# Second transformer layer: where VectorE and TensorE place the residual, the statistics and the normalizations between attention and feed-forward

## The edit

- VectorE: the next batch's statistics "L1a" of group 1 are taken out of combine and put behind normalized("L1b", 0); both normalizations "L1a" come behind hT_ffn(0). The residual of group 1 comes behind the first product of hidden(0, "ab"), and its statistics "L1b" behind all of hidden(0, "ab"), just ahead of normalized("L1b", 1).
- TensorE: h3_transposed(0) comes one step k of the outputs sooner; the residual transposes of group 1 come behind the first column block of first_layer(0).
- The attention outputs of the groups go to banks 7 and 2 instead of 2 and 3, and the feed-forward jobs in the other banks wait for group 0's output alone.
- The remainder of product 1 of (0, "ab") is made by GpSimd instead of VectorE; GpSimd's order of the powers changes.
- In (0, "h1"), column block 2 is rounded by VectorE (a copy) and no longer by a second GELU of ScalarE.

```diff
--- before.py
+++ after.py
@@ -383,7 +383,9 @@
         dve_comb = Spans(sem("dve_comb"))
         dve_hT = Events(sem("dve_hT"), [("ffn", 0), ("ffn", 1)])
         dve_hTa = Spans(sem("dve_hTa"))
-        dve_split = Events(sem("dve_split"), [(g, p, c) for g, p in hidden_order for c in cs])
+        POOL_SPLIT = (0, "ab", 1)
+        dve_split = Events(sem("dve_split"), [(g, p, c) for g, p in hidden_order for c in cs if (g, p, c) != POOL_SPLIT])
+        pool_split = Events(sem("pool_split"), [POOL_SPLIT])
         dve_res = Events(sem("dve_res"), [(p, g) for p in "AF" for g in gs2])
         dve_max = Events(sem("dve_max"), ts)
         dve_rec = Events(sem("dve_rec"), ts)
@@ -417,6 +419,11 @@
         ffn_outs = [j for o in ffn_order for j in ffn_jobs(*o)]
         FFN_BANKS = 6
 
+        OUT_BANKS = (7, 2)
+
+        def split_done(job, b):
+            return (pool_split if job == POOL_SPLIT else dve_split).now(job, b)
+
         def ffn_bank(*job):
             return 2 + (ffn_outs.index(job) + 1) % FFN_BANKS
 
@@ -435,6 +442,9 @@
 
         GATES, RANKS, COUNTS = slice(0, T * E), slice(T * E, 2 * T * E), slice(2 * T * E, 2 * T * E + E)
         L1_PARTS = [(fab, 0, 1024), (fh1, 1024, 2048), (fh2, 3072, 2048), (fy, 5120, 512)]
+
+        def act_rounds(g, part):
+            return ACT_HI[:1] if (g, part) == (0, "h1") else ACT_HI
 
         def hset(s):
             return hid[:, s] if s < 2 else hidc[:, 0]
@@ -701,10 +711,14 @@
                 if more:
                     gather(b + 1, places[2 * (T - 3):])
                 if more:
-                    for g in gs2:
-                        rstd1("L1a", g, b + 1)
-                for g in gs2:
-                    rstd1("L1b", g, b)
+                    rstd1("L1a", 0, b + 1)
+                rstd1("L1b", 0, b)
+                if more:
+                    rstd1("L1a", 1, b + 1)
+                pool.wait_ge(*act_hi.now((0, 1), b))
+                gp.tensor_tensor(hid[:, sets[0, "ab"], 1, 1, :], ring[:, 3, :], f(hid[:, sets[0, "ab"], 1, 0, :]), ALU.subtract)\
+                    .then_inc(*pool_split.raise_(POOL_SPLIT))
+                rstd1("L1b", 1, b)
                 if more:
 
                     pool.wait_ge(*dve_split.now((1, "ab", HC - 1), b))
@@ -924,10 +938,10 @@
                             rounded_product(c)
                     else:
 
-                        act.wait_ge(*dve_split.now({(0, "h1"): (0, "ab", 2 + c // 2), (0, "h2"): (1, "ab", 2 + c // 2),
+                        act.wait_ge(*split_done({(0, "h1"): (0, "ab", 2 + c // 2), (0, "h2"): (1, "ab", 2 + c // 2),
                                                     (1, "h1"): (0, "h2", c), (1, "h2"): (1, "h1", c)}[g, part], b))
                         s = HC * (2 if part == "h1" else 3) + c
-                        if c in ACT_HI:
+                        if c in act_rounds(g, part):
                             if c == 0 and (g, part) in set_free:
                                 act.wait_ge(*set_free[g, part][0].now(set_free[g, part][1], b))
                             sc.activation(ring[:, c, :], ps[:, ffn_bank(g, part, c), :], ACT.Gelu, scale=fs[:, s:s + 1])
@@ -1001,7 +1015,7 @@
                     act.wait_ge(*pe_fin.now(("O", g), b))
                     if g == 0:
                         act.wait_ge(*pe_res.before(("F", 1), b))
-                    from_psum(2 + g, tmp[:, g, :], act_y, ("A", g), ACT.Identity, scale=col(GA1, b), bias=col(GABO, b))
+                    from_psum(OUT_BANKS[g], tmp[:, g, :], act_y, ("A", g), ACT.Identity, scale=col(GA1, b), bias=col(GABO, b))
                     if g == 0:
                         load_table(ACT.Silu)
                         act.wait_ge(*pe_res.now(("h3T", 0), b))
@@ -1452,7 +1466,7 @@
                     rests(j - REST_FROM)
 
 
-            def combine(b, s):
+            def combine(b, s, measured=True):
                 own, t_, n = b, span_at(s, b), len(span(s, b))
                 dve.wait_ge(*act_y0.now(s, b))
                 for t in span(s, b):
@@ -1464,8 +1478,9 @@
                     dve.wait_ge(out_stored[b % 2][s], 16 * (b // 2))
                 v.tensor_tensor(xb[:, b % 2, t_, :], yb[:, 0, t_, :], xa[:, b, t_, :], ALU.add)\
                     .then_inc(*dve_comb.raise_(s))
-                dve.wait_ge(*dve_comb.now(s, b))
-                stats_of("L1a", s, b)
+                if measured:
+                    dve.wait_ge(*dve_comb.now(s, b))
+                    stats_of("L1a", s, b)
 
             def norm_tiles(k, g, b):
                 return span(g, b) if k == "L1a" else range(g * GT, (g + 1) * GT)
@@ -1488,9 +1503,10 @@
                 dve.wait_ge(*pe_res.now((p, g), b))
                 v.tensor_tensor(x_, x_, ps[:, bank, :].rearrange("p (t d) -> p t d", t=GT), ALU.add)\
                     .then_inc(*dve_res.raise_((p, g)))
-                if p == "A":
-                    dve.wait_ge(*dve_res.now((p, g), b))
-                    stats_of("L1b", g, b)
+
+            def residual_stats(g, b):
+                dve.wait_ge(*dve_res.now(("A", g), b))
+                stats_of("L1b", g, b)
 
             def hT_attn(s, b):
                 bank, g, tok = hT_place(s, b)
@@ -1543,27 +1559,30 @@
                         .then_inc(*dve_split.raise_((g, part, c)))
 
                 def product_remainder(c):
-                    dve.wait_ge(*act_hi.now((g, c), b))
-                    remainder(c, 2 * (c % 2) + 1)
+                    if (g, part, c) != POOL_SPLIT:
+                        dve.wait_ge(*act_hi.now((g, c), b))
+                        remainder(c, 2 * (c % 2) + 1)
 
                 for c in cs:
                     dve.wait_ge(*act_ffn.now((g, part, c), b))
                     if part == "ab":
                         dve.wait_ge(*pe_ffn.now((g, "b", c), b))
                         if c >= 2:
-                            dve.wait_ge(*dve_split.now((g, part, c - 2), b))
+                            dve.wait_ge(*split_done((g, part, c - 2), b))
                         elif g:
                             dve.wait_ge(*dve_split.now((0, "h1", 2 * c + 1), b))
                         slot = 2 * (c % 2) + 1
                         v.scalar_tensor_tensor(ring[:, slot, :], ps[:, ffn_bank(g, "b", c), :],
                                                fs[:, HC + c:HC + c + 1], ring[:, slot - 1, :], ALU.mult, ALU.mult)\
                             .then_inc(*dve_prod.raise_((g, c)))
+                        if c == 0 and midway:
+                            midway()
                         if c:
                             product_remainder(c - 1)
                         if c == HC - 1:
                             product_remainder(c)
                     else:
-                        if c in ACT_HI:
+                        if c in act_rounds(g, part):
                             remainder(c, c)
                         else:
                             split(b, dst[:, c, 0, :], dst[:, c, 1, :], ring[:, c, :], dve_split, (g, part, c))
@@ -1637,18 +1656,21 @@
                                                ALU.mult)
                     last.then_inc(*dve_c.raise_(j))
                 if more:
-                    for g in gs2:
-                        combine(b + 1, g)
+                    combine(b + 1, 0)
+                    combine(b + 1, 1, measured=False)
                 residual("A", 0, 1, b)
-                if more:
-                    normalized("L1a", 0, b + 1)
+                residual_stats(0, b)
                 normalized("L1b", 0, b)
                 if more:
-                    normalized("L1a", 1, b + 1)
+                    dve.wait_ge(*dve_comb.now(1, b + 1))
+                    stats_of("L1a", 1, b + 1)
                 hT_ffn(0, b)
-                residual("A", 1, 1, b)
-
-                hidden(0, "ab", b)
+                if more:
+                    for g in gs2:
+                        normalized("L1a", g, b + 1)
+
+                hidden(0, "ab", b, lambda: residual("A", 1, 1, b))
+                residual_stats(1, b)
                 normalized("L1b", 1, b)
                 hidden(0, "h1", b, lambda: hT_ffn(1, b))
                 hidden(1, "ab", b)
@@ -1951,7 +1973,7 @@
                 for k in ks:
                     if g == 0 and k % 2 == 0:
                         pe.wait_ge(*dve_c.now(k // 2, b))
-                    last_ = te.matmul(ps[:, 2 + g, :], cmat[:, k, :], attnT[:, k, g * GW:(g + 1) * GW],
+                    last_ = te.matmul(ps[:, OUT_BANKS[g], :], cmat[:, k, :], attnT[:, k, g * GW:(g + 1) * GW],
                                       start=k == 0, stop=k == AC - 1)
                 if AC - 1 in ks:
                     last_.then_inc(*pe_fin.raise_(("O", g)))
@@ -1971,15 +1993,17 @@
             def bank_read(job, b):
                 i = ffn_outs.index(job)
                 if i < FFN_BANKS:
-                    return act_y.now(("A", 1), b)
+                    return act_y.now(("A", int(ffn_bank(*job) == OUT_BANKS[1])), b)
```

(13 more changed lines are left out.)

## The program it belongs to

```python
h = _layernorm(x) * (1 + ca) + sa
x = x + ga * anchor_attention(h)          # 16 heads, 64 anchors; ends in out @ W_out.T + b_out
h = _layernorm(x) * (1 + cb) + sb
# feed-forward: ternary weights (-1, 0, 1), one scale for each output column
u = silu(tlin(h, w1_w, w1_s)) * tlin(h, w2_w, w2_s)      # 128 -> 512
u = gelu(tlin(u, h1_w, h1_s), approximate=False)         # 512 -> 512
u = gelu(tlin(u, h2_w, h2_s), approximate=False)         # 512 -> 512
x = x + gb * tlin(u, w3_w, w3_s)                         # 512 -> 128
```

## The kernel as it stood

| | |
|---|---|
| median of 3 runs | 799.2 us (797.95, 803.1, 799.2) |
| the profiled execution, its own time | 797.21 us |
| span in the profile, 9620 instructions | 795.5 us |
| TensorE matmul (PE) busy | 644.7 us (81%) |
| TensorE weight load (PEld) busy | 476.2 us (60%) |
| VectorE (DVE) busy | 564.8 us (71%) |
| ScalarE (ACT) busy | 401.0 us (50%) |
| GpSimd (POOL) busy | 268.4 us (34%) |
| mean granted clock of TensorE | 0.917 |

### Profiler output for the unedited kernel

How to read it: one execution, slowest core, us unless ns; L and a number is a source line. 1 busy time by engine, 2 the same in 40 slices (tenths; PEclk the granted TensorE clock), 3 DMA queues, 4 the chain that set the end, 5 groups by cost and what they waited for, 6 DMA issues and landing times.

```text
span 795.5 us, 9620 instructions
## 1 busy us (share of the span) xinstructions
PE 644.7 (81%) x2985; PEld 476.2 (60%) x2985; DVE 564.8 (71%) x1446; ACT 401.0 (50%) x698; POOL 268.4 (34%) x225
## 2 busy tenths in 40 slices
PE   5775454019999999478889999989999889999897
PEld 2665354017888888345547856567666468665575
DVE  4984666546987773699686688777686876883663
ACT  3742313317777774234348545367444376452573
POOL 6455627700000002659621237504077202142100
PEclk9977855559999998699999999999999999999999
DMA  6441147577779861100000000000010000000000
GB/s 207 133 176 36 41 175 284 207 251 234 265 259 318 294 225 55 30 17 24 24 0 1 7 33 21 20 1 8 15 32 21 7 1 1 27 1 1 0 1 28
DMA packets 25779, 69.26 MB, mean 87 GB/s; under 512 B 5296, under 2 KB 8384, under 8 KB 24384
## 3 DMA queue, kind: packets, MB, share of 16 engines
q1 hardware_dynamic: 21632, 60.24, 22.2%
q0 software_dynamic: 4096, 8.40, 3.4%
HBM read 46.46 MB, written 22.16 MB: 86 GB/s over the span
## 4 chain that ended last, share of the span: by engine, by line
PE 55%; DVE 21%; issue 8%; POOL 5%; ACT 4%; DMA 3%; another core or an unknown queue 2%; SPq 2%; DVEq 0%; ACTq 0%; POOLq 0%
PE ps L1679 14%; PE ps L1681 8%; PE ps L1675 7%; PE ps L1683 6%; PE ps L1682 6%; PE ps L1936 5%; DVE stats L1054 3%; PE ps L1954 2%; PE ps L2099 2%; POOL yb L650 2%; DVE ring L1558 2%; POOL misc L693 1%; PE ps L1924 1%; DMA raw<-in_w 1%
## 5 line engine op out<-in xcount | busy, mean ns | idle before, releaser
L650 POOL DMA_INDIRECT yb<-y_by_expert,ypos x64 | 68.3, 1067 | 169.0 <-DMA y_by_expert<-ysb 152.7
L1679 PE MATMUL ps<-hid,fh 128*128 128x512 f32 x256 | 103.1, 403 | 5.2 <-DVE hid L1542 5.2
L1681 PE MATMUL ps<-hid,fh 128*128 128x512 f32 x256 | 101.1, 395 | 0.0
L693 POOL TENSOR_TENSOR misc<-misc,ring 128x1024 f32<-128x1024 f32 x28 | 66.2, 2363 | 103.3 <-DVE ring L1532 103.0
L603 POOL DMA_INDIRECT rows_by_expert<-h,pos x64 | 64.3, 1005 | 48.2 <-DVE pos L1209 29.6
L1542 DVE TENSOR_TENSOR hid<-ring,hid 128x512 fp32r<-128x512 f32 x56 | 38.6, 689 | 40.9 <-ACT hid L934 39.3
L1679 PEld LDWEIGHTS ps<-hid,fh 128*128 128x128 f32 x256 | 48.0, 187 | 21.0 <-DVE hid L1542 10.4
L1936 PE MATMUL ps<-ring,hn 128*128 128x512 f32 x112 | 55.0, 614 | 6.5 <-DVE ring L1532 6.5
L1954 PE MATMUL ps<-attnT,cmat 128*128 128x512 f32 x128 | 56.9, 592 | 0.0
L1681 PEld LDWEIGHTS ps<-hid,fh 128*128 128x128 f32 x256 | 48.1, 188 | 10.7
L991 ACT ACTIVATE ring<-ps 128x1024 f32<-128x1024 f32 x32 | 32.7, 1023 | 36.0 <-PE ps L1924 32.3
(11 more groups left out here) (327 smaller groups left out, 1690.8 us busy)
## 6 DMA issues: line engine op xcount, KB each, us to landing
wbuf<-w_split SPq DMA_DIRECT2D x46, 512.0 KB, 5.4
w_split<-parts SPq DMA_DIRECT2D x4, 2048.0 KB
raw<-in_w SPq DMA_DIRECT2D x8, 512.0 KB, 8.1
xs<-rows_by_expert SPq DMA_DIRECT2D x16, 256.0 KB, 5.5
y_by_expert<-ysb SPq DMA_DIRECT2D x16, 256.0 KB, 4.3
ffn_raw<-in_ffn SPq DMA_DIRECT2D x1, 2816.0 KB
rows_by_expert<-zeros SPq DMA_DIRECT2D x9, 256.0 KB, 6.6
xa<-in_x SPq DMA_DIRECT2D x4, 512.0 KB, 4.9
```

Of the source, the lines that this page charges most:

```text
L650: gp.indirect_dma_start(yb[:, k, t, :], None, ydisp, bass.IndirectOffsetOnAxis(ypos[:, b, k, t:t + 1].bitcast(U32), 0))\
L693: gp.tensor_tensor(asum, asum, ring[:, 2 * (t % 2):2 * (t % 2) + 2, :] .rearrange("p a n -> p (a n)"), ALU.add).then_inc(*pool_asum.raise_(t))
L1679: te.matmul(out_, w(0), x(0), start=first, stop=False)
L1681: return te.matmul(out_, w(0), x(1), start=False, stop=last_)
```

## A guess before measuring

The second layer was taken to be bound by TensorE, so only gaps opened or closed there count, once per batch. About 5.0 us lost and 2.8 regained gave plus 2.2 us: 801.0 us, range 795.0 to 805.0.

## On the chip

Run time went up by 0.56%.

| | before | after |
|---|---|---|
| median (25 runs each) | 803.52 us | 807.38 us |
| ratio to before, 95% interval | | 1.0056 (1.0036 to 1.0075) |
| profiled execution, its own time | 797.21 us | 809.3 us |
| span in the profile | 795.5 us | 807.6 us |
| TensorE, VectorE, ScalarE, GpSimd busy | 644.7, 564.8, 401.0, 268.4 us | 652.7, 563.5, 399.5, 273.2 us |

The change makes the kernel 0.56% slower; this ratio and its interval are taken from undisturbed executions alone and are not the quotient of the two medians. The two profiled spans differ by 12.1 us, but 5.0 us of that lie ahead of the second layer's first output matmul (392.2 us before, 397.2 us after), where nothing was changed. From that matmul to the end it is 403.3 us before (795.5 less 392.2) and 410.4 us after.

The account below looks back on a forecast made before the run.

Parts of the forecast that it names:

- The step that failed: Ahead of the second h3 transposes TensorE waits some 2.6 us; net loss there 1.2 us a batch, up to 1.5.
- ScalarE's shorter list: One GELU rounding less ahead of the table load and the SiLU that TensorE waits for: 0.69 us given back.
- The forecast chances: Whole kernel: faster by over 1% 0.12, within 1% 0.80, slower by over 1% 0.08.
- GpSimd's remainder: In the first hidden set, VectorE's fourth product waits for the remainder now made by GpSimd, about 1.2 us.

## Looking back

### Why the prediction was nearly right in its steps and too low in its number

**The direction and the place held.** It was said that the change closes several short waits of TensorE in each batch of the second layer, and opens one, since the second group's statistics now stand behind the first hidden set. That is what the trace shows. In the first batch, three waits of 0.87, 0.72 and 0.77 us fell to 0, 0.16 and 0.18 us, and one of 2.32 us appeared ahead of the second h3 transposes, where about 2.6 us were forecast. The wait of 1.64 us ahead of the first h3 transposes was 0.26 us in the first batch after, but only 0.7 us of that is the change: VectorE had paused for 0.88 and 0.57 us in the batch before and not in the batch after, between its eight products of cmat, the matrix for the attention output, which stand ahead of all that the change touches. With the same pauses the wait is 0.95 us after, and the transposes start 1.55 us sooner, as forecast (1.5 us); without pauses the wait is 0.25 us in both kernels.

**The main cause of the loss is the late statistics.** With that one move made alone in the kernel before, it took 799.14 us against 790.01 us, ratio 1.0114 (1.0073 to 1.0155); with all of the change but that move, 790.58 us, ratio 1.0007 (0.9971 to 1.0043). The chain is 1.5 us of statistics, 1.01 us of GpSimd's power and 1.11 us of normalization, in series on the path to TensorE, where before the power had long been made (at 413.95 us) when the normalization came up (at 418.67 us). At full clock and without such pauses of VectorE a batch lasts 110.92 us before, 110.7 us with the change but for the late statistics, 111.7 us with the full change and 112.5 us with the late statistics alone.

**The step that failed: a wait of 2.3 us was priced at its own length.** The sum took each matmul behind the wait at full clock, so the half clock was a term put at nothing. In two profiles of the kernel after, six of the eight waits were followed by a stretch in which the granted clock fell to half and a matmul took 0.63 instead of 0.39 us. Two batches of one profile, alike but for that, lasted 111.73 and 113.29 us: 1.56 us for each, some 4.7 us for three. With eight extra matmuls in the wait, which left 0.44 us of it, no such stretch came in eight batches.

**The sum of the rest was near.** The forecast was 5.0 us lost up to the second h3 transposes over the four batches and 2.8 us regained behind them, a net of plus 2.2 us. The first profile of before has VectorE's pauses in its first and third batch. Set against batches of the kernel after with the same pauses, these transposes come 0.67, 1.36, 0.64 and 1.7 us later, so 4.4 us lost; some 0.5 us a batch comes back behind them, 0.25 in the last, so 1.8 us regained. That is plus 2.6 us. Two terms were both too large and nearly cancelled, which is luck: where VectorE had paused, the loss was about 0.65 us and not 1.2, since the first hidden set ended 1.8 us sooner and not 1.3; and ScalarE's shorter list gave back 0.5 us and not 0.69. With three half-clock stretches the sum is 7.3 us; the second layer grew from 403.3 to 410.4 us in the first profile of each kernel, by 7.1 us.

**The number.** 801.0 us was forecast (795 to 805), 807.38 us came. (799.2 and 2.2 us make 801.4; 801.0 was written.) The larger part of the miss is the base: it was a median of three runs, 799.2 us, and over 25 runs the kernel before takes 803.52 us, which is 4.3 of the 6.4 us. Taken from that base, the same sum gives 805.7 us, some 2 us too low. The measured ratio of 1.0056 (1.0036 to 1.0075) is some 4.5 us (2.9 to 6.0), again some 2 us more than the sum. The half clock of the profiles is large enough to make this, but that it makes it in the timed runs is argued and not shown.

**The forecast chances** put 0.80 on a time within 1%, and so it came out, as a small but clear loss.

**GpSimd's remainder and the rounding** were side terms. GpSimd's took 1.29 us (1.2 us had been put down), and VectorE waited 0.69 us for it in each batch, without harm to the total: the kernel with them, but with the statistics in their old place, ran in 1.0007 of before. The Trainium skill, "GPSIMD Engine Reference", section "Key points", calls VectorE roughly twice as fast in elementwise work; the trace agrees, with 1.29 against 0.69 us for the same subtraction.

**What stays open.** How many of the timed runs have the half clock, and how much of the 4.5 us it makes there, is not settled. On one chip the kernel after took 805.14 us and the one with the filled wait 801.88 us, but the ratios, 1.005 and 1.0053, overlap. On another chip the late statistics cost their share without any half clock in the profile: 1.008 (1.0037 to 1.0123) with the wait filled, 1.0114 with the late statistics alone. How often VectorE's pauses come in ordinary runs, and why, is open too, and they change what the full change costs: at full clock a batch grows by 0.8 us without them (110.92 to 111.73 us) and by 0.1 to 0.2 us with them (112.3 to 112.44 us). They account for most of what looked odd between the second layers of single profiles: 399.8 us with the statistics in their old place and 407.9 us with the late statistics alone are to be set against some 400.6 us for before without pauses (an estimate from its batch of 110.92 us), and not against its 403.3 and 404.7 us. That gives minus 0.8 and plus 7.3 us, of the size of the timed ratios of 1.0007 and 1.0114. No profile of before was taken on the chip of these two, so that its pauses were missing there is not shown.

### What to carry to other kernels

Work moved off a busy engine's path has a consumer: before statistics are put behind a set of other work, follow them to the engine that waits (here through three operations on two engines to a transpose), and leave them where that chain still runs under other matmuls. A wait of TensorE like the one here, 2.3 us in the midst of full-clock work, should be priced with a chance of a half-clock stretch behind it (six of eight here with the full change, none of four with one move of it). Before a wait of one batch is set against that of another, look whether the engines ahead of it ran alike. And where the effect is half a per cent, three runs of before are no base for an absolute number; forecast the ratio.

### What the runs showed of the hardware

The same wait of 2.31 to 2.33 us was followed by half clock in some batches and not in others of the same execution (three of four in each of two profiles of the kernel after, none of four with the late statistics alone), while waits of 1.6 us ahead of the first h3 transposes (before) and of 1.67 us ahead of the h1 layer (statistics in their old place) were followed by full clock. A stretch cost 1.56 us.

VectorE, in one and the same code, made its eight products of cmat in 3.52 us in some batches and stood still between them in others, for 0.88 and 0.57 us, or for 2.2 us in all. A batch of the kernel before lasted 112.3 instead of 110.9 us with the two pauses, one of the kernel after 112.4 instead of 111.7 us. The cause is open. And the part of the kernel ahead of the second layer's first output matmul, which no run here changed, lay between 379.9 and 399.3 us from one profile to the next.
